# A transformer block on eight cores: the first stage's scratch laid out by partition, small loads first, the mixer's constants through POOL's queue

### What does this kernel compute?

```
xBCzA = input_ @ in_proj_w.T                      # 1536 conv channels, 512 gate, 64 steps
xBC = silu(conv1d(xBC, conv1d_weight, 4 taps) + conv1d_bias)
dt = softplus(A_log)                              # 64 heads
Lm = exp(segsum(-dt))                             # decay inside each chunk of 128 tokens
...
out = ((y_ssm + D * x_in) * silu(z + z_bias)) @ out_proj_w.T
x = layernorm(x + out)
```

### What does the change do?

The scratch gets the head as its outermost dimension, so that one partition's parts of a group are contiguous both in SBUF and in device memory. The convolution's taps arrive from the host laid out by partition. The three small loads are issued on ACT ahead of the weights. The seven loads of the mixer's constants (2.2 MB) are issued by POOL in place of SP.

```diff
@@ block.sync of the first stage
-            for t, name in ((keep["ident"][:], "identity"), (keep["sum_masks"][:], "sum_masks"), (keep["d_row"][:], "d_rows")):
-                sp.dma_start(t, ins[name]).then_inc(mixer_in, 16)
-            for k in range(2):
-                sp.dma_start(keep["mov"][:, k], ins["mov_const"]).then_inc(mixer_in, 16)
-                sp.dma_start(keep["stat"][:, k], ins["stat_const"]).then_inc(mixer_in, 16)
             for g in range(groups):
                 sp.wait_ge(parts_ready, g + 1)
-                sp.dma_start(scratch["parts"][C4 * g:C4 * (g + 1)].rearrange("c h k s -> h c k s"), parts[:, g]).then_inc(parts_out, 16)
+                sp.dma_start(scratch["parts"][:, C4 * g:C4 * (g + 1)], parts[:, g]).then_inc(parts_out, 16)
             sp.wait_ge(mixer_in, 16 * 7)
             sp.wait_ge(parts_out, 16 * groups)
@@ block.scalar
+            act.dma_start(keep["conv_w"][:], ins["conv_w"]).then_inc(small_in, 16)
+            act.dma_start(keep["conv_b"][:], ins["conv_b"]).then_inc(small_in, 16)
+            act.dma_start(keep["z_b"][:], ins["z_b"]).then_inc(small_in, 16)
             for k in range(KD):
                 act.dma_start(w_raw[:, k], w_src[:, k]).then_inc(w_in[k], 16)
             act.dma_start(wo_raw[:], ins["w_outT"].rearrange("(k p) c -> p k c", p=P)).then_inc(wo_in, 16)
-            act.dma_start(keep["conv_w"][:], ins["conv_w"].rearrange("(t p) k -> p t k", p=P)).then_inc(small_in, 16)
-            act.dma_start(keep["conv_b"][:], ins["conv_b"]).then_inc(small_in, 16)
-            act.dma_start(keep["z_b"][:], ins["z_b"]).then_inc(small_in, 16)
@@ block.gpsimd
+            for t, name in ((keep["ident"][:], "identity"), (keep["sum_masks"][:], "sum_masks"), (keep["d_row"][:], "d_rows")):
+                pool.dma_start(t, ins[name]).then_inc(mixer_in, 16)
+            for k in range(2):
+                pool.dma_start(keep["mov"][:, k], ins["mov_const"]).then_inc(mixer_in, 16)
+                pool.dma_start(keep["stat"][:, k], ins["stat_const"]).then_inc(mixer_in, 16)
             pool.wait_ge(small_in, 48)
@@ block.sync of the mixer
-                        src = scratch["parts"][4 * i + q + 1:4 * i + q + 2]
+                        src = scratch["parts"][:, 4 * i + q + 1:4 * i + q + 2]
...
-                                             rows[:, :, blk * Q:(blk + 1) * Q]).then_inc(parts_in[k], 16)
+                                             rows[:, :, blk * Q:(blk + 1) * Q].rearrange("h c s -> c h s")).then_inc(parts_in[k], 16)
...
-                            sp.dma_start(stat[r:r + 8, k], rows.rearrange("c (g j) z -> (c j) g z", g=G)).then_inc(parts_in[k], 16)
+                            sp.dma_start(stat[r:r + 8, k], rows.rearrange("(g j) c z -> (c j) g z", g=G)).then_inc(parts_in[k], 16)
@@ host layouts and program
-        "conv_w": c(x["L0_attn_conv1d_weight"].reshape(CONV * P, 4)),
+        "conv_w": c(x["L0_attn_conv1d_weight"].reshape(CONV, P, 4).transpose(1, 0, 2)),
-        scratch = {"parts": nc.dram_tensor("parts_scratch", [CHUNKS, H, 3, P], BF16).ap()}
+        scratch = {"parts": nc.dram_tensor("parts_scratch", [H, CHUNKS, 3, P], BF16).ap()}
```

### Where does the old version spend its time?

The page is one execution under the profiler, slowest core; times in us unless marked ns, Lnnn a source line. Parts: engine busy times, 40 slices in busy tenths (PEclk is TensorE's granted clock), DMA queues, the critical chain, the costliest instruction groups (busy, mean ns, idle before and its releaser), DMA issues. The chain is left out here.

```text
span 874.3 us, 15183 instructions; the slowest of 8 cores (861.2 to 874.3 us)
## 1 busy us (share of the span) xinstructions
PE 670.2 (77%) x5642; PEld 552.4 (63%) x5642; DVE 655.1 (75%) x1328; ACT 405.8 (46%) x793; POOL 329.0 (38%) x267
## 2 busy tenths in 40 slices
PE   3607788779879896978969862999599796658993
PEld 3506666567767775866757641788489675447883
DVE  0639797997988999899999945887589555836555
ACT  1406565565556574764746522434167440314220
POOL 0211346445554383662836752100055331602331
PEclk9999798888778798896988965999789786859998
DMA  8120000000000000000200014000144000000000
GB/s 242 52 73 14 1 11 7 1 11 12 13 9 3 13 12 12 9 5 12 84 11 10 11 43 160 0 1 1 45 131 145 27 1 2 0 5 1 1 1 25
DMA packets 33242, 26.57 MB, mean 30 GB/s; under 512 B 16280, under 2 KB 30104, under 8 KB 32724
## 3 DMA queue, kind: packets, MB, share of 16 engines
q1 hardware_dynamic: 28896, 21.33, 8.3%
q10 hardware_dynamic: 4272, 4.26, 1.7%
HBM read 24.27 MB, written 1.31 MB: 29 GB/s over the span
## 5 line engine op out<-in xcount | busy, mean ns | idle before, releaser
L681 POOL TENSOR_TENSOR mix_decay<-mix_decay,mix_cb 128x512 f32<-128x512 f32 x128 | 178.0, 1412 | 67.8 <-ACT mix_cb L609 36.6
L732 DVE SCALAR_TENSOR_TENSOR mix_xbc<-mix_raw,keep_conv_w,mix_xbc 128x256 f32<-128x256 f32 x288 | 179.3, 690 | 2.2 <-ACT mix_xbc L630 1.1
L71 PE MATMUL mix_ps_proj<-mix_x_hi,keep_w_hi 128*128 128x256 f32 x236 | 82.9, 351 | 31.5 <-POOL mix_x_lo L697 28.4
L602 ACT ACTIVATE mix_decay<-mix_ps_decay 128x1024 f32<-128x1024 f32 x64 | 65.8, 1028 | 55.5 <-PE mix_ps_decay L465 54.3
L71 PEld LDWEIGHTS mix_ps_proj<-mix_x_hi,keep_w_hi 128*128 128x128 f32 x236 | 51.4, 218 | 38.8 <-POOL mix_x_lo L697 28.8
L72 PE MATMUL mix_ps_proj<-mix_x_lo,keep_w_hi 128*128 128x256 f32 x236 | 72.8, 308 | 0.0
L73 PE MATMUL mix_ps_proj<-mix_x_hi,keep_w_lo 128*128 128x256 f32 x236 | 72.6, 308 | 0.0
L812 DVE TENSOR_TENSOR mix_state<-mix_state,mix_sums 64x256 f32<-64x256 f32 x64 | 46.1, 720 | 28.0 <-PE mix_ps_off L547 26.4
L422 PE MATMUL mix_ps_misc<-mix_decay,mix_x_blocks 128*32 128x128 f32 x1024 | 47.5, 310 | 13.2 <-ACT all_u L650 10.2
L72 PEld LDWEIGHTS mix_ps_proj<-mix_x_lo,keep_w_hi 128*128 128x128 f32 x236 | 51.9, 220 | 1.1
L73 PEld LDWEIGHTS mix_ps_proj<-mix_x_hi,keep_w_lo 128*128 128x128 f32 x236 | 51.5, 218 | 0.0
(11 more groups left out here) (401 smaller groups left out, 1936.5 us busy)
## 6 DMA issues: line engine op xcount, KB each, us to landing
sum_gu_raw<-w_gate_up SPq DMA_DIRECT2D x8, 512.0 KB, 4.0
steps_w_raw<-w_projT ACTq DMA_DIRECT2D x2, 1024.0 KB, 7.7
keep_xT<-xT SPq DMA_DIRECT2D x4, 512.0 KB, 15.8
mix_x_res<-x SPq DMA_DIRECT2D x16, 128.0 KB, 2.1
sum_d_raw<-w_down SPq DMA_DIRECT2D x8, 256.0 KB, 4.2
keep_mov<-parts_scratch SPq DMA_DIRECT2D x96, 8.0 KB
keep_mov<-mov_const SPq DMA_DIRECT2D x2, 752.0 KB
parts_scratch<-steps_parts SPq DMA_DIRECT2D x4, 192.0 KB, 8.1
```

The source lines that it names most:

```text
L71: nc.tensor.matmul(out, l_hi, r_hi, start=first, stop=False)
L602: nc.scalar.activation(decay[:, m % 2], ps_decay[:], ACT.Exp).then_inc(exp_done, 1)
L681: mm = nc.gpsimd.tensor_tensor(d4[:, t], d4[:, t], cb[:, sc % 2, g:g + 1, :].broadcast_to([P, 8, Q]), ALU.mult)
L732: nc.vector.scalar_tensor_tensor(to, raw[:, j, 3 - k:3 - k + GROUP], conv_w[:, j, 3 - k:4 - k], to, ALU.mult, ALU.add).then_inc(taps, 1)
```

### How fast was the old version?

| what | us |
|---|---|
| median of 3 runs | 876.77 (873.73 to 910.92) |
| profiled execution, slowest of 8 cores | 874.3 (cores: 861.2 to 874.3) |
| PE busy | 670.2 (77%) |
| DVE busy | 655.1 (75%) |
| ACT busy | 405.8 (46%) |
| POOL busy | 329.0 (38%) |

### Did it help?

The edit saved 0.62% of the run time.

| | before | after |
|---|---|---|
| median, us (19 runs each) | 876.77 | 872.22 |
| ratio | | 0.9938, 95% interval 0.9912 to 0.9964 |
| profiled execution, slowest core, us | 874.3 | 871.2 |
| start of the mixer, mean of 8 cores, us | 62.1 | 58.5 |
| end of DVE's last split in the first stage, mean, us | 49.1 | 56.8 |

The kernel became 0.6% faster, 5.4 us by the ratio (3.2 to 7.7). The medians and the highest times are over all runs, and the ratio leaves out three runs of the kernel before and two of the kernel after in which the cores of a die ran at a lower clock and took over 900 us. The forecast was a gain of 13.3 us, to 863.5 us. The first stage became 3.6 us shorter, and 5.4 us is not distinguishable from that.

What follows compares the result with a forecast made beforehand. SP's queue of stores, not computation, was taken to end the first stage: 62.06 - 47.84 = 14.2 us, less about 0.7 for the barrier, gives 13.5. 876.8 - 13.5 = 863.3; predicted 863.5 us, range 857 to 870.

Steps and rivals of the forecast that it cites:

- transfers, not computation, ended the stage before: End of the first stage: nothing computes from 47.84 to 62.06 us, and SP's queue of stores ends last.
- the stores leave SP early once the constants are off its queue: SP's queue, first stage: free at about 4.7 us, with the last store landed by about 45 us, ahead of DVE's end.
- I let these cancel: Start of the first stage: ACT gains 1 to 2 us, the second tokens come 1 to 3 us later; net taken as nothing.
- the stores themselves take over 4 us each to issue: SP's queue, first stage: four stores of the decay's parts, issued from 36.19 us for 18.18 us.
- 0.7 us for the barrier: Between last computation and mixer: about 0.7 us taken off the 14.2 us wait, leaving a gain of 13.5 us.
- a gain in the first stage reaches the end: After the first stage: nothing later overlaps it, so the whole 13.5 us should come off the total.
- the scattered reads of the new scratch: Mixer: its first decay product runs at 97.2 us, far from its loads, so these reads cost nothing.

### Why was the prediction wrong?

The main cause of the measured outcome: the change took away a wait of about 13 us at the first stage's end, and its early loads on POOL put 7.8 us of delay at the stage's start, since they share the DMA engines with the tokens on which the computation waits. With those loads held back until the tokens were in, and nothing else changed, the mixer started at 49.3 us in place of 58.5, and the kernel took 864.51 us (median of 4 runs, 860.22 to 872.69) in place of 872.22. The start of the mixer shows it on every core (47.9 to 52.0 us against 57.6 to 59.2); the interval of the kernel's time is wide (ratio to the kernel before 0.9829 to 0.9971) and overlaps that of the change (0.9912 to 0.9964).

The sum, by the means of eight cores: before, DVE's last split ended at 49.1 us and the mixer started at 62.1, a wait of 13.1 us. After, the split ends at 56.8 us (7.8 us later) and the mixer starts 1.7 us behind it, at 58.5. So 13.1 - 7.8 - 1.7 = 3.6 us are left.

- That transfers, not computation, ended the stage before, and that the stores leave SP early once the constants are off its queue: right. After the change the last store has landed about 5 us before DVE is done.
- The failed step: "I let these cancel". The prediction set 1 to 2 us gained by an early ACT against 1 to 3 us lost by late tokens, and gave no working for the loss. With the constants moved to POOL and nothing else changed, DVE's last split ended at 58.1 us, so the loss was 9.1 us. The small loads issued early and the new scratch together gave 1.3 us of it back (56.8 us), which is the size forecast for the gain. The first logs (PE's products that give the steps, one group for each group of tokens) did start early after the change, at 5.98 us in place of 12.11 in the two profiles, and then PE idled 14.47 us for the next tokens. What brought the 1.3 us is not shown. ACT's early start is unlikely: before the change ACT, though held until 17.4 us, had to wait for PE's second group of logs on all eight cores (0.4 to 2.0 us), so the tokens set the pace and not ACT. On the slowest core before:

```profile
21.36 0.38 ACT L205 ACTIVATE steps_positive<-steps_a_log 128x256 f32<-128x256 f32 x1 [1.56 <-PE steps_a_log L171]
```

- Why the tokens were so late. The trace of before had the warning: the DMA engines were at 77 to 100% up to 18 us, and 2.3 MB more at the 266 GB/s that flowed from 12 to 24 us after the change is an estimate of 8.6 us. That the tokens are issued first on their queue does not put them first. From 12 to 24 us the three queues moved 252, 253 and 253 packets, and the tokens, with the smallest packets on average, got 15% of the bytes. With the large constant cut from rows of 8 KB into rows of 2 KB (one execution), the counts were 440, 434 and 438, the tokens' bytes in that time rose from 0.49 to 0.84 MB, and the second tokens came 2.8 us earlier. In the kernel before, the two queues at work from 12 to 18 us already moved equal counts, 535 and 529 packets. The Trainium skill says in "DMA: Bandwidth & Descriptors", section "Queues, rings and completion order", that each engine goes round-robin between the queue rows it has work for, at packet granularity; by that rule, the trace agrees.
- A reason that was wrong: "the stores themselves take over 4 us each to issue". It divided a row of 18.18 us by its four stores, but these were queued behind the constants, and single ones held the queue for 1.2 to 10.6 us. With the constants moved to POOL and the scratch in its old layout, a store took 0.59 us to issue and 2.8 us to land. With the new layout but the constants on SP's queue, the kernel took 877.32 us, no faster than before (ratio 0.9994). The part of the new layout and the early small loads in the kernel's time is too small to measure, and the two were not tried apart.
- Why the constants held SP's queue was not asked. They span 94 partitions, and alone on SP's queue they moved at about 53 GB/s with 12.2 to 12.6% of the engines' time, as much as 2 of 16. Split into loads of 80 and 14 partitions, still on SP's queue behind the tokens, they moved at 223 GB/s with 101% of the engines' time on the slowest core, were issued by 19.15 us in place of 37.98, the mixer started at 48.7 us in place of 62.7 and the kernel took 863.77 us. The same page of the Trainium skill, in its section "Why a DMA increments its semaphore by 16 and not by 1", has a DMA use the largest number of engines up to 16 that divides the slowest dimension of both its sides: that is 2 for 94, 16 for 80 and 14 for 14. The shares measured agree with 2 engines before the split and with 16 after it; the 14 of the small loads cannot be told apart in them.
- The time from the last computation to the mixer's start was sized at 0.7 us for the barrier and took 1.7. The wait was taken from one core (14.2 us), where the mean is 13.1. Together these cost the forecast 2 us, beside the 7.8 us of the failed step.
- That a gain in the first stage reaches the end held. From the mixer's start to a core's end the mean over the cores is 803 to 807 us in the profiles of all seven kernels, before 805.0 and after 806.9, though the stage's end lies anywhere from 48.7 to 62.7 us. The medians moved with the stage: by 12.3 us when the mixer started 13.4 us earlier (the constants split on SP's queue), by 3.9 us for 2.3 (only the move to POOL), within what the intervals allow. Whether the scattered reads of the new scratch cost a microsecond of these 800 can't be told from such profiles, as single cores differ by more than 10 us.

### What carries over to other kernels?

A load that nothing waits for soon is not free when it starts with loads that are waited for: here the order of issue did not hold between queues, so hold it back by a wait or put it behind them on their own queue. When a queue is held for long by one transfer, look at the share of engines it runs on before moving it elsewhere; here, with the layout and the reordering in both, cutting 94 partitions into 80 and 14 gave 12.3 us and the move to POOL 5.4. A row of several DMA issues shows how long the queue was held, not what one of them costs.

### What did the runs show of the hardware that was not expected?

- Queues share the DMA engines by packets, not by bytes: 252, 253 and 253 packets in 12 us with 1.50, 1.20 and 0.49 MB. This holds while each queue has work for the engines: before the change the two queues were equal from 12 to 18 us (535 and 529) and not from 18 to 24 us (712 and 1,453).
- A load of 94 partitions on SP's queue ran at 53 GB/s; on POOL's queue two such loads of 752 KB landed with a median of 8.3 us when the tokens were already in.
- The gap from DVE's last instruction to the mixer's start, the same on all eight cores to 0.02 us, was 1.1 us when POOL had issued no transfers in the stage, 1.7 us in the three kernels in which it issued seven, whether from the start or only once the tokens were in, and 2.2 us with thirteen, when the large constant was cut into four loads. Why was not tested.
